# A graph network's last layer: one scatter per tile of nodes for rows and features together, and trip counts loaded phase by phase

### What is the reference?

```python
def _L3_gnn_ref(x, edge_index):
    src, dst = (edge_index[0], edge_index[1])
    messages = mobius_add(x[src], -x[dst])
    def body(out, em):
        m, idx = em
        return (out.at[idx].set(mobius_add(out[idx], m)), None)
    total, _ = jax.lax.scan(body, out0, (messages, dst))
    count = jnp.zeros((n,), dtype=x.dtype).at[dst].add(1.0)
    aggr = mobius_scalar_mul((1.0 / jnp.maximum(count, 1.0))[:, None], total)
    return mobius_add(x, aggr)
...
x = x + _L2_gnn_ref(h, edge_index, ...)
h = jnp.maximum(_layernorm(x, axis=-1), 0.0)
x = x + _L3_gnn_ref(h, edge_index)
```

### What was edited?

Three things are changed. The buffer `sorted_rows` gets rows of 260 columns (132 of the table's row and 128 of the node's features), `sorted_x` is gone, and `table_sb` has the same 260 columns, into which ACT copies the features of each group; GpSimd scatters one row of 260 columns for each tile and the scan reads its two parts from there. GpSimd's transfers now also wait for that copy. And `walk` loads a phase's counts at that phase's start and the last two counts after all phases.

```diff
-        sorted_rows = dram("sorted_rows", (T * P, RW), FP)
-        sorted_x = dram("sorted_x", (T * P, D), FP)
+        sorted_rows = dram("sorted_rows", (T * P, TW), FP)
...
-                table_sb = sb("table_sb", [P, T, RW], FP)
+                table_sb = sb("table_sb", [P, T, TW], FP)
...
+                    if root is None:
+                        act.activation(m["table_sb"][:, tiles_of(g, k), RW:TW], x_sb[:, tiles_of(g, k), :], ACT.Copy) \
+                            .then_inc(x_kept, 1)
...
                         pool.wait_ge(squared, g + 1)
-                        pool.dma_start(table[:, t0:t1, :], m["table_sb"][:, t0:t1, :]).then_inc(tabled, 16)
+                        pool.dma_start(table[:, t0:t1, :], m["table_sb"][:, t0:t1, 0:RW]).then_inc(tabled, 16)
+                        pool.wait_ge(x_kept, g + 1)
                         for t in range(t0, t1):
                             pool.indirect_dma_start(m["sorted_rows"], sorted_at(t), m["table_sb"][:, t, :], None).then_inc(tabled, 16)
-                        for t in range(t0, t1):
-                            pool.indirect_dma_start(m["sorted_x"], sorted_at(t), x_sb[:, t, :], None).then_inc(tabled, 16)
-                    pool.wait_ge(tabled, 16 * (GROUPS + 2 * T))
+                    pool.wait_ge(tabled, 16 * (GROUPS + T))
...
-            bodies = [eng.value_load(trips[0:1, g:g + 1], min_val=0, max_val=BLOCK) for g in range(NP)]
-            begins = [0] + [eng.value_load(trips[0:1, NP + g:NP + g + 1], min_val=0, max_val=BLOCK) for g in range(NP - 1)]
-            more = eng.value_load(trips[0:1, 2 * NP - 1:2 * NP], min_val=0, max_val=E // KB)
-            ended = eng.value_load(trips[0:1, 2 * NP:2 * NP + 1], min_val=0, max_val=2 * BLOCK)
-            doubled = begins[1]
+            load = lambda at, most: eng.value_load(trips[0:1, at:at + 1], min_val=0, max_val=most)
+            bodies, begins, doubled = [], [0], None
             for g in range(NP):
+                bodies.append(load(g, BLOCK))
+                if g:
+                    begins.append(load(NP + g - 1, BLOCK))
+                    doubled = begins[1]
                 with eng.If(bodies[g] > 0):
...
                 if g:
                     end(g)
+            more = load(2 * NP - 1, E // KB)
+            ended = load(2 * NP, 2 * BLOCK)
             with eng.If(more > 0):
...
-                sync.dma_start(own[:, TALL:T, :], m["sorted_rows"][TALL * P:T * P, :].rearrange("(t p) d -> p t d", p=P)).then_inc(owned, 16)
-                sync.dma_start(own_x[:, :, :], m["sorted_x"].rearrange("(t p) d -> p t d", p=P)).then_inc(x_owned, 16)
+                sync.dma_start(own[:, TALL:T, :], m["sorted_rows"][TALL * P:T * P, 0:RW].rearrange("(t p) d -> p t d", p=P)).then_inc(owned, 16)
+                sync.dma_start(own_x[:, :, :], m["sorted_rows"][:, RW:TW].rearrange("(t p) d -> p t d", p=P)).then_inc(x_owned, 16)
```

More of the change, by code:

```diff
@@ L1150, in conv_layer @@
             squares = sb("squares", [P, T, D], HF)
-            pad_cleared, squared, tabled = sem("pad_cleared"), sem("squared"), sem("tabled")
+            pad_cleared, squared, x_kept, tabled = sem("pad_cleared"), sem("squared"), sem("x_kept"), sem("tabled")
             most, most_all = sb("most", [P, len(STOPS)], FP), sb("most_all", [P, len(STOPS)], FP)
@@ L1663, in _ @@
             def _(sync):
-                sync.dma_start(own[:, 0:TALL, :], m["sorted_rows"][0:TALL * P, :].rearrange("(t p) d -> p t d", p=P)).then_inc(owned, 16)
-                sync.dma_start(own[:, TALL:T, :], m["sorted_rows"][TALL * P:T * P, :].rearrange("(t p) d -> p t d", p=P)).then_inc(owned, 16)
-                sync.dma_start(own_x[:, :, :], m["sorted_x"].rearrange("(t p) d -> p t d", p=P)).then_inc(x_owned, 16)
+                sync.dma_start(own[:, 0:TALL, :], m["sorted_rows"][0:TALL * P, 0:RW].rearrange("(t p) d -> p t d", p=P)).then_inc(owned, 16)
+                sync.dma_start(own[:, TALL:T, :], m["sorted_rows"][TALL * P:T * P, 0:RW].rearrange("(t p) d -> p t d", p=P)).then_inc(owned, 16)
+                sync.dma_start(own_x[:, :, :], m["sorted_rows"][:, RW:TW].rearrange("(t p) d -> p t d", p=P)).then_inc(x_owned, 16)
                 sync.wait_ge(owned, 32)
```

### Where does the old version spend its time?

The page is one execution under the profiler, slowest core; times in us unless marked ns, Lnnn a source line. Parts: engine busy times, 40 slices in busy tenths (PEclk is TensorE's granted clock), DMA queues, the critical chain, the costliest instruction groups (busy, mean ns, idle before and its releaser), DMA issues. The chain is left out here.

```text
span 3134.3 us, 49862 instructions
## 1 busy us (share of the span) xinstructions
PE 1667.3 (53%) x15126; PEld 1122.1 (36%) x15126; DVE 2018.9 (64%) x9315; ACT 846.8 (27%) x1810; POOL 1035.3 (33%) x1090
## 2 busy tenths in 40 slices
PE   1699999997999989999787880000000000000000
PEld 1499999993555545555443440000000000000000
DVE  7799999983444401112452332688888888888885
ACT  1377777760000001001001010222232322222231
POOL 6200000000000050000000056777777777777741
PEclk8799999998999999999887995555555555555555
DMA  4145455458888598884954573222222222222110
GB/s 111 56 196 236 197 211 228 188 225 300 276 272 276 185 307 292 273 272 151 338 177 149 176 238 89 55 55 54 55 54 55 54 55 54 55 54 55 51 36 14
DMA packets 271034, 483.97 MB, mean 154 GB/s; under 512 B 29120, under 2 KB 239934, under 8 KB 264454
## 3 DMA queue, kind: packets, MB, share of 16 engines
q1 hardware_dynamic: 232310, 409.22, 37.2%
q0 software_dynamic: 34624, 70.83, 8.7%
q10 hardware_dynamic: 3920, 2.03, 0.2%
HBM read 354.49 MB, written 127.54 MB: 154 GB/s over the span
## 5 line engine op out<-in xcount | busy, mean ns | idle before, releaser
L1323 PE MATMUL bank<-l_slot,parts 128*128 128x512 f16 (+1 forms) x4550 | 904.7, 357 | 41.9 <-DMA l_slot<-adj 23.1
L1676 POOL DMA_INDIRECT g_ring<-table,g_source x764 | 725.9, 950 | 261.5 <-issue 235.6
L1323 PEld LDWEIGHTS bank<-l_slot,parts 128*128 128x128 f16 x4550 | 400.1, 99 | 487.2 <-DMA l_slot<-adj 23.5
L818 ACT ACTIVATE b_batch<-bank 128x1000 f16<-128x1000 f32 (+1 forms) x400 | 393.6, 989 | 170.7 <-PE bank L857 165.3
L871 PE MATMUL bank<-b_batch,parts 128*128 128x128 f16 (+1 forms) x6250 | 402.5, 218 | 2.0 <-issue 2.0
L871 PEld LDWEIGHTS bank<-b_batch,parts 128*128 128x128 f16 x6250 | 373.0, 98 | 14.4 <-issue 2.1
L1738 ACT ACTIVATE parts<-g_ring,g_c 128x128 f32<-128x128 f32 x764 | 227.4, 386 | 410.5 <-DVE g_c L1896 410.5
L1430 DVE SCALAR_TENSOR_TENSOR l_acc<-bank,rcnt,l_acc 128x128 f32<-128x128 f32 x200 | 56.9, 344 | 425.0 <-PE bank L1334 425.0
L1486 POOL CAST place_i<-place 128x25 int32<-128x25 f32 x1 | 0.2, 205 | 980.2 <-POOLq L84 980.2
L1363 ACT ACTIVATE l_sums<-bank,unscales 128x512 f32<-128x512 f32 (+1 forms) x91 | 57.7, 634 | 948.5 <-PE bank L1323 948.5
L1912 DVE SCALAR_TENSOR_TENSOR bank<-bank,g_ab,parts 128x128 f32<-128x128 f32 x876 | 242.4, 351 | 55.3 <-ACT parts L1738 51.3
(11 more groups left out here) (297 smaller groups left out, 2109.2 us busy)
## 6 DMA issues: line engine op xcount, KB each, us to landing
l_slot<-adj SPq DMA_DIRECT2D x60, 1664.0 KB, 7.3
adj<-b_batch SPq DMA_DIRECT2D x49, 2000.0 KB, 9.7
l_slot<-adj SPq DMA_DIRECT2D x60, 1536.0 KB, 6.7
l_slot<-sum_adj SPq DMA_DIRECT2D x18, 1664.0 KB, 9.4
l_slot<-sum_adj SPq DMA_DIRECT2D x18, 1536.0 KB, 9.5
sum_adj<-b_total SPq DMA_DIRECT2D x49, 400.0 KB, 11.6
g_ring<-table,g_source POOLq DMA_INDIRECT x764, 2.5
l_column<-sum_adj SPq DMA_DIRECT2D x6, 1664.0 KB, 12.1
```

Source lines behind the costliest of these rows:

```text
L818: act.activation(batch[:, e, 0:n, :, at:at + 4], counts.rearrange("p n (h c) -> p h c n", h=n), ACT.Copy).then_inc(evicted, 1)
L1323: one = pe.matmul(bank, now[:, a, part, :], slot[hb % slots][:, 0:n, (a - a0) * NB:(a - a0 + 1) * NB], start=(k == 0 and a == 0 and part = ...
L1676: pool.indirect_dma_start(l.ring[:, k, t, :], None, table, bass.IndirectOffsetOnAxis(l.source[:, k, t:t + 1], 0)) \
```

### What were the times without the change?

| | before |
|---|---|
| median of 3 runs | 3137.97 us (3135.46 to 3139.58) |
| profiled execution, time | 3136.14 us |
| profiled execution, span | 3134.3 us |
| DVE busy | 2018.9 us (64%) |
| PE busy | 1667.3 us (53%) |
| POOL busy | 1035.3 us (33%) |
| POOL gathers of the scan (`g_ring`, `g_ring_a`) | 764 + 112, mean 950 and 951 ns |

### What was predicted before the run?

The prediction took GpSimd, behind with transfers before an unbroken line of gathers, as the bound: gains 17.2 us minus costs 7.3, about 10 us, giving 3127.5 us, 8 times in 10 between 3121 and 3132.

### Faster or slower?

The edit saved 0.54% of the run time.

The changed kernel takes 3120.63 us, the median of 6 runs (3118.76 to 3126.17), against 3137.34 us for 6 runs of the kernel before (3135.02 to 3139.84). The ratio is 0.9946, with a 95% interval of 0.9935 to 0.9957: about 16.7 us, or 0.5%, faster.

A forecast was written before the change was run, and what follows sets the result against it.

The forecast's parts named there:

- the step on the costs: After the first gather: DVE's loads at five phase starts 6.2 us, GpSimd's two after the last output 1.1 us; 7.3 together.
- the 16 us that it allowed for boundaries that hide all loads: Boundaries between scan phases: gain up to 16 us, instead of about 10, if they hide DVE's loads.
- The main cause: End of last convolution: GpSimd, behind with transfers, issues half the scatters; last issue near 1887 instead of 1897.5, 10.5 us earlier.
- Twelve loads ahead of the first gather: Before the scan's first gather: twelve of GpSimd's thirteen count loads, 0.56 us each, leave the stretch, gaining 6.7 us.
- Five boundaries at 6.2 us: Start of each of five scan phases: DVE does two loads of 0.62 us, costing 6.2 us where all lie on the path.
- 1.1 us for GpSimd's last two loads: After the last output has landed: GpSimd does two loads, costing 1.1 us.
- The rival: Five phase boundaries: loads bring one more 2.84 us pause at each, 14 us, ending near 3142 us; chance of slower 0.02.

### Why was the prediction partly wrong?

The prediction was 3127.5 us, some 10 us of gain; measured were 16.7 us, and 3120.63 us lies just under its range, which began at 3121. The direction and the main mechanism held. What failed was the step on the costs, which charged DVE's loads at all five boundaries, and two terms that the prediction had at nothing: GpSimd's wait behind its last transfer, and the stretch behind the last output. Even the 16 us that it allowed for boundaries that hide all loads lies under what was measured.

**The main cause held.** The kernel is faster because GpSimd, which was behind with its transfers at the end of the last convolution, issues half as many scatters there. From ACT's normalisation of the sixth of seven groups of nodes to the last scatter it takes 9.65 us instead of 20.59, so 10.9 us less; the prediction had 10.5. Only the nine scatters that fell away behind the fifth group's table write bring this. The sixteen ahead of it bring nothing: up to there GpSimd had kept pace with DVE, and it now idles, 5.80 us ahead of the fifth group's table write. With the merged scatter alone and all loads as before, the kernel took 3122.47 us against 3134.25, a ratio of 0.9961 (0.9945 to 0.9976). The scan's first phase passes such a gain on whole, since it is one line of gathers: from the first gather to the last sum of that phase it is 997.54 us before and 997.41 after, and 997.41 to 998.38 over all six kernels.

**Twelve loads ahead of the first gather: held.** The prediction had GpSimd save 6.7 us by doing twelve of its thirteen loads after the scan's first gather. With the merged scatter in place, putting GpSimd's loads late brings the first gather from 14.14 to 7.60 us behind the last scatter, 6.5 us. The Trainium skill, in "DMA: Bandwidth & Descriptors", section "Latency and other measured facts", gives about 600 ns as the floor of a `tensor_load`, the name that the trace has for these loads. This case's traces show 0.55 us from one to the next on GpSimd and 0.62 on DVE, and about 0.3 us for the load itself; GpSimd's lies a little under that floor, and the measured number decides.

**Five boundaries at 6.2 us: mis-sized, 3.6 us measured.** The prediction let DVE pay two loads of 0.62 us at the start of each of five phases. Four stretches hold them: from the last sum of the first phase to the first finish of completed tiles, and from each finish to the next. They grew by 1.63, -0.06, 0.62 and 1.45 us. Only two boundaries pay in full: the one behind the first phase and the one behind the fifth, where DVE's last operation of the phase has been waited for and nothing is queued. At the first of them DVE's two loads take 1.25 us (2894.29 to 2895.54) and the rest is a pause that was 0.37 us longer. At the other three the loads stand right behind the finish of completed tiles, whose last writes (1.7 to 1.9 us) are queued and run on while the queue does the loads; there they cost nothing behind the first finish and 0.62 us behind the second. With DVE's loads put ahead of the finish, the three stretches grew by 3.3 us more; with DVE's and ACT's loads moved back ahead of the scan, they were within 0.2 us of before, each of the four. Against the kernel with the merged scatter alone, where the four were 0.9 us longer than before without any late load, the loss is 2.7 us, so the 3.6 are good to about a microsecond. The Trainium skill's "Perfetto Trace Analysis", section "Per-engine timelines", draws DVE's sequencer and its execution queue as separate actors, the sequencer being free once an instruction is pushed; the load that stands inside a run of seven gapless DVE operations shows just that.

**1.1 us for GpSimd's last two loads: held by itself, and hidden in the sum.** From the last output to the end of the span the loads add 1.2 us (16.4 instead of 15.2 us with the late loads alone, 14.7 instead of 13.5 in the two kernels with the merged scatter). But the merged scatter takes 1.7 us from the same stretch, a term that the prediction did not have, so in sum it shrank by 0.5.

**The step that was missing: GpSimd's wait behind its last transfer.** The prediction took the 16 us between the last scatter and the first gather to shrink by the loads alone. In the changed kernel the DRAIN instruction in GpSimd's queue there takes 2.68 us instead of 4.73. With the loads late and the scatters as before it took 4.72, and with the scatters merged and the loads as before 2.69, so it goes with the scatters. The wait ahead of it grew by 0.2 us, which leaves a gain of 1.8 us.

**The rival.** The prediction's way to a slower kernel, one more pause of 2.8 us at each boundary, did not come. The pause at the end of the first phase went from 2.84 to 3.21 us, and with DVE's and ACT's loads back at the front it is 2.74.

The sum by the stretches is 10.9 us up to the last scatter, 8.4 from there to the first gather and 0.1 in the first phase gained, 3.6 lost at the boundaries, 0.5 gained at the end: 16.3 us. That agrees with the 16.7 us timed. The two parts are unequal: late loads on all engines, without the merged scatter, gave a ratio of 0.9994 (0.9985 to 1.0003), as of the 6.6 us won before the scan 3.5 were lost again at the boundaries, 1.2 at the end, and 0.6 in the first phase, which is within its spread.

What stays open is why the drain, and the stretch behind the last output, go with the scatters. The merged kernel has half as many scatters of about twice the width, idle stretches of 5.8 us among them, and a program that is laid out otherwise; no run here took these apart.

### What carries over to other kernels?

Where an engine that issues transfers one by one is behind at the end of a stage, and the next stage begins with a long line of its own issues, each issue that is merged away in the part where that engine is behind is worth up to its whole price, here 1.25 us. An issue merged away earlier, where it still keeps pace with the engine that feeds it, is worth nothing: of 25 scatters that went, nine counted. In this kernel a pair of register loads on DVE cost its full 1.25 us only where DVE's data path had run empty, and 0 to 0.6 us behind queued work: put such a load behind queued work that nothing waits for, and look in the chain of waits whether the load stands between two pieces of that work or in a gap. And move such a load late only on the engine whose start is the bottleneck; here GpSimd's late loads gained 6.6 us, and those of DVE and ACT only cost time.

### What did the runs show of the hardware that was not expected?

The drain of GpSimd's queue behind its transfers is not a constant: 4.72 and 4.73 us in the two kernels with 50 scatters, 2.68 to 2.69 us in the four with 25.

The stretch between the last output and the end of the span changed although none of its own transfers did. From the start of the last output's issue to the start of the final drain it is 4.75 us before and 2.7 with the merged scatter alone, 6.0 with the late loads alone and 3.9 with both. So the merged scatter, 1200 us earlier, goes with 2.0 us less in either pair, while the final drain itself is 9.37 to 9.38 us in all six. The difference has one place: from the branch that skips the last loop to the drain it is 2.45 and 2.50 us in the two kernels with 50 scatters and 0.39 to 0.40 in the four with 25. No run here shows why.

A pause of 2.7 to 3.3 us stands in DVE's queue in all six kernels at the end of the first phase, and once more ahead of the last finish. Both times it begins right behind the branch that skips a phase without trips. With DVE's loads put ahead of the finish, the pause stood ahead of the loads, between them and that branch. Its length does not follow whether loads were done before it: ahead of the first finish it is 2.84 us in the kernel before, 3.27 with the merged scatter alone and 2.73 with the late loads alone. Six more pauses of this size, 2.70 to 3.25 us, stand inside the first phase, each behind the branch that closes a trip of its loop, where the chain of waits runs through GpSimd. Nothing in the profile shows what fills them.
